# Moving the dense tiles around the attention's exponential, and VectorE's addition into the picks

## The chip, the cores and the metric

The program runs on one core of one Trainium2 chip. A core has five engines with instruction queues of their own: TensorE (PE, matmuls; its weight loads are the rows PEld), VectorE (DVE), ScalarE (ACT), GpSimd (POOL) and SyncE (SP). Each works its queue off in order; semaphores join them. The metric is the device time of one execution in microseconds (us). Three executions of the kernel before took 14849.8, 14818.39 and 14837.24 us, a median of 14837.24 us. A fourth was profiled.

## The reference

The program is a tower of eight layers over 4 x 2048 tokens of width 64; the last is the product-key attention that the change touches. Cut to it:

```python
q = (x @ Wq).reshape(b, n, HEADS, DIM) * DIM ** (-0.5)          # 8 heads of 64
kv_scores, indices = _pk(x, Wq_pk, pk_keys)                     # top 16 of 64 x 64 keys, softmax
k = jnp.einsum('bnhk,bnhkd->bnhd', kv_scores, keys_table[ind])
v = jnp.einsum('bnhk,bnhkd->bnhd', kv_scores, values_table[ind])
sim = jnp.where(causal, jnp.einsum('bihd,bjhd->bhij', q, k), neg)
attn = jax.nn.softmax(sim, axis=-1)
out = jnp.einsum('bhij,bjhd->bhid', attn, v)
return out.transpose(0, 2, 1, 3).reshape(b, n, HEADS * DIM) @ Wo
```

So every token picks, for every head, 16 of 4096 table rows by the sum of two key scores, averages them with softmax weights into a key and a value of its own, and a causal attention over 2048 such tokens follows. The result is added to the stream `h`.

## The kernel before

The layer is `mix_heads` (blocks named `l3m_` in the profile). It works on quads: 512 tokens (4 tiles of 128) of one batch entry and one head, 128 in all. One loop of 537 sub-steps, written out by each engine for itself, does one tile of several stages at once; a quad takes four sub-steps. The order of an engine's instructions is the order of the Python code of its block; there is no scheduler behind it. Three kinds of work run side by side in a sub-step.

**Picks.** VectorE finds the top 16 of one tile: `top` (the two lists of 16), `top_pairs` (the 16 best sums), then `rank` or `decode`. It also makes the row maxima of the attention scores (`peak`) and adds the finished attention output to `h` (`scale`, L2663 and L2666).

**Values of the table.** For five heads of eight the 16 rows are fetched by GpSimd's gathers (L2244) and weighted by ScalarE's copies (`part_up`, L2424, 10 in a sub-step). For the other three heads, the dense ones, no gather is made: the softmax weights of all 4096 rows are built for 512 tokens, 128 rows at a time. Such a piece is a *dense tile*; there are 1536, three in each of 512 sub-steps. A dense tile `k` goes through one PSUM buffer, DX, in a strict sequence:

- `level` (PE, L2323): one matmul into DX
- `lift` (ACT, L2463): V from DX
- `cross` (PE, L2329 three times, and L2330): four matmuls, DX again
- `grow` (ACT, L2467): W = exp(DX)
- `blend` (PE, L2339): W times the table's rows, added up in `acc`

The helper `onward(k)` is `blend(k - 1)` followed by `level(k)`; both wait for `grow(k - 1)`.

**Attention.** Sub-step `s` attends tile `n = s - 24`: `attend` is ScalarE's exponential of the score row (L2450), 128 to 2048 columns wide; `scores(n + 1)` (PE, L2296) writes the next row into the same PSUM tile S, so it waits until that exponential has read it. The row is then turned in chunks of 512 columns: `flip` (PE, L2303), `take_flip` (ACT, L2459), `mixing` (PE, L2313). A tile has 1, 2, 3 or 4 chunks; each count belongs to 128 of the 512 tiles. The first `mixing` of a tile also waits for VectorE's addition of the tile before (`pe.wait_ge(scaled, n)`). In every fourth sub-step `make` builds the next quad's keys and values, with ScalarE's `take_made`.

497 sub-steps have both an attention tile and dense tiles; 15 have dense tiles alone, ahead of the first attention, and the last 15 have attention alone.

Of the kernel before, what the change touches and what calls it, by code (L numbers as in the profile page):

```python
# [2101 lines left out]
def mix_heads(nc, table, h, hT, ident, ones, wsim, iota, wq, wo, mask, lanes, sel, counts, push, least):  # L2102
# [21 lines left out]
    def pieces(s):  # L2124

        k = RATE * (s - PIECES_FROM)
        return list(range(max(k, 0), min(k + RATE, TILES * DQ)))
# [22 lines left out]
    for s in range(STEPS):  # L2150
# [3 lines left out]
        n = tile_at(s)  # L2154
# [11 lines left out]
    with Scope(nc, "l3m") as u:  # L2166
# [85 lines left out]
        def _(pe):  # L2252
# [73 lines left out]
            def cross(k):  # L2326
                pe.wait_ge(lifted, k + 1)
                for i, x in enumerate((high, mid, tail)):
                    pe.matmul(DX[:], sel[:, k % TILES, :], x[:, k // TILES % 2, :], start=(i == 0), stop=False)  # L2329
                pe.matmul(DX[:], push[:], V[:], start=False, stop=True).then_inc(crossed, 1)  # L2330
# [11 lines left out]
            def onward(k):  # L2342
                if k >= 1:
                    blend(k - 1)
                level(k)
# [17 lines left out]
            for s in range(STEPS):  # L2363
                n, nxt = tile_at(s), tile_at(s + 1)
                todo = pieces(s)
                p, t = pick_at(s + 1)
                if t == 0:
                    similarities(p)
                if todo:
                    onward(todo[0])  # L2370
                elif pieces(s - 1):
                    blend(TILES * DQ - 1)
                if nxt is not None:
                    scores(nxt)
                chunks = depth[n] // 4 + 1 if n is not None else 0
                if n is not None:
                    pe.wait_ge(expd, n + 1)
                for c in range(max(chunks, len(todo))):
                    if c < chunks:
                        flip(n, c)  # L2380
                    if c < len(todo):
                        cross(todo[c])
                    if c < chunks:
                        mixing(n, c)
                    if c + 1 < len(todo):
                        onward(todo[c + 1])
                if made_at(s):
                    make(*made_at(s))
                if dense_picked(s, 5) is not None:
                    turn_dense(dense_picked(s, 5))  # L2390
                if dense_picked(s, 7) is not None:
                    spread_inverse(dense_picked(s, 7))

        @block.scalar
        def _(act):
# [19 lines left out]
            def part_up(some):  # L2415
                for k in some:
                    unit, j = k // TOPK, k % TOPK
                    g, t = unit // QUAD, unit % QUAD
                    if j == 0:
                        act.wait_ge(shared, g + 1)  # L2420
                        if unit >= 2:
                            act.wait_ge(summed, unit - 1)
                        act.wait_ge(*arrived(unit))
                    copy = act.activation(spread[:, unit % 2, :, j], got[:, unit % GOT, j, :], ACT.Copy,  # L2424
                                          scale=weight[:, g % RING, t, j:j + 1])
                    if j == TOPK - 1:
                        copy.then_inc(parted, 1)
# [15 lines left out]
            def attend(n):  # L2443
                act.wait_ge(peaked, n + 1)
                if n >= 1:
                    act.wait_ge(mixed, chunk0[n])
                if n >= 2:
                    act.wait_ge(scaled, n - 1)
                to = (depth[n] + 1) * P
                act.activation(prob[:, 0:to], S[:, 0:to], ACT.Exp,  # L2450
                               bias=nmax[:, n % 2:n % 2 + 1], accum_out=psum[:, n % 2:n % 2 + 1]).then_inc(expd, 1)
# [9 lines left out]
            def lift(k):  # L2461
                act.wait_ge(levelled, k + 1)
                act.activation(V[:], DX[:], ACT.Relu, bias=least[:], scale=-1.0).then_inc(lifted, 1)  # L2463

            def grow(k):
                act.wait_ge(crossed, k + 1)
                act.activation(W[:], DX[:], ACT.Exp).then_inc(grown, 1)  # L2467
# [26 lines left out]
            for s in range(STEPS):  # L2494
                n, todo = tile_at(s), pieces(s)
                mine, share = copies(s), -(-COPIES // 4)
                p, t = pick_at(s + 1)
                if t == 0:
                    take_similar(p)
                if n is not None:  # L2500
                    attend(n)
                if todo:
                    lift(todo[0])
                part_up(mine[0:share])
                chunks = depth[n] // 4 + 1 if n is not None else 0
                for c in range(max(chunks, len(todo))):
                    if c < chunks:
                        take_flip(n, c)
                    if c < len(todo):
                        grow(todo[c])  # L2510
                    part_up(mine[(c + 1) * share:(c + 2) * share])
                    if c + 1 < len(todo):
                        lift(todo[c + 1])
                part_up(mine[(max(chunks, len(todo)) + 1) * share:])
                if made_at(s):
                    take_made(*made_at(s), (tile_at(s + 2) // QUAD) % 2)
                p, t = pick_at(s - 1)
                if t == QUAD - 1:
                    weigh(p)
                if dense_picked(s, 5) is not None:  # L2520
                    take_dense(dense_picked(s, 5))
                if dense_picked(s, 6) is not None:
                    round_left(dense_picked(s, 6))
                if dense_picked(s, 7) is not None:
                    take_inverse(dense_picked(s, 7))

        @block.vector
        def _(dve):
# [148 lines left out]
            for s in range(STEPS):  # L2677
                n = tile_at(s)
                todo = pieces(s)
                done = [(i, k // TILES - 1) for i, k in enumerate(todo) if k and k % TILES == 0]  # L2680
                if not todo and pieces(s - 1):
                    done = [(0, DQ - 1)]
                when, held = done[0] if done else (None, None)
                if n is not None:
                    peak(n)
                if when == 0:
                    store(held)
                before = tile_at(s - 1)
                if before is not None:
                    scale(before)  # L2690
                p, t = pick_at(s - 2)
                if t == QUAD - 1:
                    share(p)
                p, t = pick_at(s)
                kind, g = picks[p] if p is not None else (None, None)
                d = dense_picked(s, 6)
                if d is not None:
                    dve.wait_ge(highd, d + 1)
                    dve.tensor_tensor(shown[:], shown[:], high[:, d % 2, :], ALU.subtract).then_inc(leftd, 1)
                d = dense_picked(s, 7)  # L2700
                if d is not None:
                    dve.wait_ge(midd, d + 1)
                    dve.tensor_tensor(tail[:, d % 2, :], shown[:], mid[:, d % 2, :], ALU.subtract).then_inc(taild, 1)  # L2703
                if kind:
                    dve.drain()
                    if t == 0:
                        dve.wait_ge(t_taken, T_at["sim", p] + 1)
                    top(t, p % 2)
                if when == 1:
                    store(held)  # L2710
                if kind:
                    top_pairs(kind, t, p % 2)
                if kind == "d":
                    if t == 0 and g:
                        dve.wait_ge(t_made, T_at["ranks", g - 1] + 1)
                    rank(t, 0)
                elif kind and t == QUAD - 1:
                    dve.drain()
                    decode(g, p % 2, 0)
                if when is not None and when >= 2:  # L2720
                    store(held)
                unit = unit_summed(s)
                if unit is not None:
                    sum_up(unit)
                if kind == "d":
                    rank(t, 1)
                    if t == QUAD - 1:
                        dve.drain()
                        centre(g, p % 2)
                elif kind and t == QUAD - 1:  # L2730
                    decode(g, p % 2, 1)
# [142 lines left out]
```

## Time and profile before

| | |
|---|---|
| the profiled execution | 14807.74 us (its span: 14806.0 us, 136705 instructions) |
| median of three others | 14837.24 us |
| TensorE busy | 10223.7 us, 69% of the span |
| VectorE busy | 9620.4 us, 65% |
| ScalarE busy | 6826.5 us, 46% |
| GpSimd busy | 6995.4 us, 47% |
| mean granted TensorE clock | 0.817 of full speed |

The layer in question fills the last three fifths of the span: the first exponential of its attention starts at 6108.5 us, the last one at 14772.6 us. In a timeline a row begins with its start and its duration; the bracket at its end is how long the engine stood still ahead of an instruction and which instruction ended that. Matmuls overlap, and a matmul's row includes its way through the array, so that a pause of the engine is somewhat longer than the idle time shown.

### The profile page before, as it was taken

How to read it: one execution, taken by the hardware profiler on the slowest of the kernel's cores; microseconds unless marked ns; L12 is line 12 of the kernel's file. 1: busy time of each engine (PE TensorE's matmuls, PEld its weight loads, DVE VectorE, ACT ScalarE, POOL GpSimd, SP SyncE). 2: the span in 40 equal slices, each digit the busy share in tenths (PEclk: the TensorE clock that was granted, in tenths of full speed). 3: DMA queues.
4: the chain of work that ended last, by engine and by line, in shares of the span. 5: the costliest groups of instructions: out<-in, count | busy, mean ns of one | idle time of the engine just before them, and what ended most of it. 6: DMA issues, size and time to landing. Idle time of an engine off the chain costs nothing.

```text
span 14806.0 us, 136705 instructions
## 1 busy us (share of the span) xinstructions
PE 10223.7 (69%) x38012; PEld 5294.3 (36%) x38012; DVE 9620.4 (65%) x22115; ACT 6826.5 (46%) x13997; POOL 6995.4 (47%) x5868
## 2 busy tenths in 40 slices
PE   1565555555546563788878888888787878787877
PEld 0352222122232131244444444444444444444444
DVE  3333888888847847666666666666666666766661
ACT  0112433333310021566666666666656666666663
POOL 3000667677700000655555655655556565656561
PEclk9555777777757775899888889989989898989896
DMA  1000222222200000111111111111111111111110
GB/s 24 0 14 3 98 97 108 95 109 107 108 12 14 13 6 19 46 44 38 46 40 43 42 43 37 46 40 47 40 42 41 43 42 44 41 43 43 41 42 16
DMA packets 288953, 672.57 MB, mean 45 GB/s; under 512 B 114114, under 2 KB 170993, under 8 KB 253786
## 3 DMA queue, kind: packets, MB, share of 16 engines
q0 software_dynamic: 168448, 338.54, 8.8%
q1 hardware_dynamic: 119818, 326.20, 6.5%
q8 instruction: 269, 4.41, 0.1%
q14 instruction: 418, 3.42, 0.1%
HBM read 647.53 MB, written 8.42 MB: 44 GB/s over the span
## 4 chain that ended last, share of the span: by engine, by line
PE 39%; ACT 11%; DVE 5%; issue 4%; DVEq 2%; ACTq 0%
PE l3m_acc L2339 8%; PE l3m_DX L2329 8%; PE l3m_S L2296 7%; PE l3m_O L2313 6%; ACT l3m_V L2463 4%; PE l3m_T L2303 3%; PE l3m_DX L2330 2%; ACT l3m_prob L2450 2%; PE l3m_DX L2323 2%; ACT l3m_W L2467 2%; PE l3m_T L2262 1%; PE l3m_T L2283 1%; PE l3m_T L2270 1%; DVEq L2583 1%; ACT l3m_spread L2424 1%
## 5 line engine op out<-in xcount | busy, mean ns | idle before, releaser
L2244 POOL DMA_INDIRECT l3m_got<-in_l_table,l3m_row x5120 | 5044.4, 985 | 3658.0 <-issue 1494.9
L2339 PE MATMUL l3m_acc<-l3m_W,l3m_values 128*128 128x512 f32 x3072 | 1864.0, 691 | 293.5 <-ACT l3m_W L2467 289.9
L2424 ACT ACTIVATE l3m_spread<-l3m_got,l3m_weight 128x128 f32<-128x128 f32 x5120 | 1927.0, 493 | 41.2 <-issue 41.0
L2467 ACT ACTIVATE l3m_W<-l3m_DX 128x512 f32<-128x512 f32 x1536 | 917.2, 597 | 1171.1 <-PE l3m_DX L2330 1169.1
L2463 ACT ACTIVATE l3m_V<-l3m_DX,l3k_least 128x512 bf16<-128x512 f32 x1536 | 1052.2, 685 | 672.8 <-PE l3m_DX L2323 671.2
L1262 POOL TENSOR_TENSOR m_mul<-m_st,m_wide_c 128x2048 f32<-128x2048 f32 x256 | 1157.4, 4521 | 150.0 <-DVE m_st L1415 143.7
L2329 PE MATMUL l3m_DX<-l3m_high,l3k_sel 128*128 128x512 bf16 x1536 | 634.1, 413 | 621.5 <-ACT l3m_V L2463 621.5
L2459 ACT ACTIVATE l3m_probT<-l3m_T 128x512 f32<-128x512 f32 (+3 forms) x1280 | 678.9, 530 | 800.7 <-PE l3m_T L2303 795.5
L2666 DVE SCALAR_TENSOR_TENSOR tower_h<-l3m_O,l3m_pinv,tower_h 128x64 f32<-128x64 f32 x512 | 145.4, 284 | 1349.2 <-PE l3m_O L2313 1332.2
L1295 PE MATMUL m_W<-m_mul,tower_ident 128*128 128x512 f32 (+1 forms) x1536 | 835.0, 665 | 206.5 <-POOL m_mul L1262 205.6
L1308 PE MATMUL m_W<-m_split,l1a_sel 128*128 128x512 bf16 x1024 | 373.9, 455 | 767.1 <-DVE m_st L1415 754.8
L2313 PEld LDWEIGHTS l3m_O<-l3m_vo_g,l3m_probT 128*128 128x128 f32 x5440 | 763.4, 204 | 241.3 <-ACT l3m_probT L2459 157.8
L2313 PE MATMUL l3m_O<-l3m_vo_g,l3m_probT 128*128 128x64 f32 x5440 | 772.2, 285 | 59.1 <-ACT l3m_probT L2459 58.3
L2303 PE MATMUL l3m_T<-tower_ident,l3m_prob 128*128 128x128 f32 x4352 | 796.8, 304 | 2.2 <-ACT l3m_prob L2450 2.2
L2303 PEld LDWEIGHTS l3m_T<-tower_ident,l3m_prob 128*128 128x128 f32 x4352 | 568.2, 156 | 597.0 <-issue 551.0
L2296 PE MATMUL l3m_S<-l3m_kvT_g,l3m_qT 64*128 64x512 f32 (+3 forms) x1600 | 563.7, 693 | 286.0 <-ACT l3m_prob L2450 285.4
L2646 DVE TENSOR_REDUCE l3m_kv<-l3m_spread 128x128 f32<-128x2048 f32 x320 | 727.4, 2273 | 8.3 <-ACT l3m_spread L2424 8.1
L2657 DVE TENSOR_REDUCE l3m_nmax<-l3m_S 128x1 f32<-128x128 f32 (+15 forms) x512 | 661.3, 1292 | 39.4 <-issue 0.7
L2339 PEld LDWEIGHTS l3m_acc<-l3m_W,l3m_values 128*128 128x128 f32 x3072 | 500.1, 205 | 521.3 <-ACT l3m_W L2467 460.9
L2450 ACT ACTIVATE l3m_prob<-l3m_S,l3m_nmax 128x128 f32<-128x128 f32 (+15 forms) x512 | 592.2, 1157 | 159.1 <-DVE l3m_nmax L2657 133.4
L1405 DVE TENSOR_TENSOR m_W<-m_dtx,m_W 128x1024 f32<-128x1024 f32 x512 | 618.5, 1208 | 22.0 <-PE m_W L1308 21.4
L2323 PE MATMUL l3m_DX<-l3m_ranksT,l3k_sel 128*128 128x512 bf16 x1536 | 622.5, 405 | 1.7 <-DVE l3m_tail L2703 1.7
(677 smaller groups left out, 20209.2 us busy)
## 6 DMA issues: line engine op xcount, KB each, us to landing
m_wide_c<-l1a_c SPq DMA_DIRECT2D x256, 1024.0 KB, 4.7
l3m_got<-in_l_table,l3m_row POOLq DMA_INDIRECT x5120
l3m_values<-in_l_table SPq DMA_DIRECT2D x48, 512.0 KB, 4.0
l0i_img<-in_l_x SPq DMA_DIRECT2D x4, 1024.0 KB, 8.2
l2r_x<-l2a_hT SPq DMA_DIRECT2D x8, 512.0 KB, 5.4
qp_inw<-in_q_inw SPq DMA_DIRECT2D x1, 2336.0 KB, 7.9
l_kept<-l0t_xt,l0t_row POOLq DMA_INDIRECT x128, 2.2
l1a_c<-m_mul SPq DMA_DIRECT2D x16, 128.0 KB, 2.6
```

The source lines that it names most:

```text
L1262: pool.tensor_tensor(mul[:, k % 2], st[:, k % 2], wide_c[:, k % CRING], ALU.mult).then_inc(multiplied, 1)
L2244: pool.indirect_dma_start(got[:, unit % GOT, j, :], None, table, bass.IndirectOffsetOnAxis(ap=row[:, unit // QUAD % RING, unit % QUAD, j:j ...
L2296: last = pe.matmul(S[:, c * CH:hi], qT[k:k + D, slot, t * P:(t + 1) * P], kvT[kind][k:k + D, c * CH:hi], start=True, stop=True)
L2303: last = pe.transpose(T[:, (a % 4) * P:(a % 4 + 1) * P], prob[:, a * P:(a + 1) * P], ident[:])
L2313: last = pe.matmul(O[:, n % 2 * D:(n % 2 + 1) * D], probT[:, (chunk0[n] + c) % 2, (a % 4) * P:(a % 4 + 1) * P], vo[kind][:, a, :], start=( ...
L2323: pe.matmul(DX[:], sel[:, k % TILES, :], ranksT[:, k // TILES % 2, :], start=True, stop=True).then_inc(levelled, 1)
L2329: pe.matmul(DX[:], sel[:, k % TILES, :], x[:, k // TILES % 2, :], start=(i == 0), stop=False)
L2339: pe.matmul(acc[:], values[:, tile, :], W[:], start=(tile == 0), stop=(tile == TILES - 1)).then_inc(blended, 1)
L2424: copy = act.activation(spread[:, unit % 2, :, j], got[:, unit % GOT, j, :], ACT.Copy, scale=weight[:, g % RING, t, j:j + 1])
L2450: act.activation(prob[:, 0:to], S[:, 0:to], ACT.Exp, bias=nmax[:, n % 2:n % 2 + 1], accum_out=psum[:, n % 2:n % 2 + 1]).then_inc(expd, 1)
L2463: act.activation(V[:], DX[:], ACT.Relu, bias=least[:], scale=-1.0).then_inc(lifted, 1)
L2467: act.activation(W[:], DX[:], ACT.Exp).then_inc(grown, 1)
```

## The change

TensorE and ScalarE get a new order within a sub-step, and VectorE's `scale` moves. Nothing is added or removed.

```diff
 # TensorE
                 if todo:
                     onward(todo[0])
+                    cross(todo[0])
...
-                for c in range(max(chunks, len(todo))):
+                for c in range(max(chunks, 2 * len(todo) - 2)):
                     if c < chunks:
                         flip(n, c)
-                    if c < len(todo):
-                        cross(todo[c])
+                    if c < 2 * len(todo) - 2:
+                        (cross if c % 2 else onward)(todo[c // 2 + 1])
                     if c < chunks:
                         mixing(n, c)
-                    if c + 1 < len(todo):
-                        onward(todo[c + 1])
 # ScalarE
-                if n is not None:
-                    attend(n)
                 if todo:
                     lift(todo[0])
                 part_up(mine[0:share])
+                if todo:
+                    grow(todo[0])
+                if n is not None:
+                    attend(n)
...
-                    if c < len(todo):
-                        grow(todo[c])
+                    if c < 2 * len(todo) - 2:
+                        (grow if c % 2 else lift)(todo[c // 2 + 1])
                     part_up(mine[(c + 1) * share:(c + 2) * share])
-                    if c + 1 < len(todo):
-                        lift(todo[c + 1])
 # VectorE
-                if before is not None:
-                    scale(before)
...
                     top(t, p % 2)
+                if before is not None:
+                    scale(before)
```

So the first dense tile of a sub-step runs from `blend` to `cross` (TensorE) and from `lift` to `grow` (ScalarE) ahead of the exponential; the other two are spread over up to four turns of the loop over chunks, half a tile in each.

TensorE, the sub-step that attends a row of 1408 columns (three chunks), before. `l3m_DX` is the dense tile's buffer, `l3m_S` the score row, `l3m_T` the flips, `l3m_O` the mixing, `l3m_acc` the blend:

```order
L2323 MATMUL l3m_DX<-l3m_ranksT,l3k_sel 128x512
L2296 MATMUL l3m_S<-l3m_kvT_g,l3m_qT 128x512 x3
L2303 MATMUL l3m_T<-tower_ident,l3m_prob 128x128 x4
L2329 MATMUL l3m_DX<-l3m_high,l3k_sel 128x512
L2329 MATMUL l3m_DX<-l3m_mid,l3k_sel 128x512
L2329 MATMUL l3m_DX<-l3m_tail,l3k_sel 128x512
L2330 MATMUL l3m_DX<-l3m_V,l3k_push 128x512
L2313 MATMUL l3m_O<-l3m_vo_g,l3m_probT 128x64 x4
L2339 MATMUL l3m_acc<-l3m_W,l3m_values 128x512
L2323 MATMUL l3m_DX<-l3m_ranksT,l3k_sel 128x512
L2303 MATMUL l3m_T<-tower_ident,l3m_prob 128x128 x4
```

The same sub-step of the changed kernel, from the same `level` on:

```order
L2323 MATMUL l3m_DX<-l3m_ranksT,l3k_sel 128x512
L2329 MATMUL l3m_DX<-l3m_high,l3k_sel 128x512
L2329 MATMUL l3m_DX<-l3m_mid,l3k_sel 128x512
L2329 MATMUL l3m_DX<-l3m_tail,l3k_sel 128x512
L2330 MATMUL l3m_DX<-l3m_V,l3k_push 128x512
L2296 MATMUL l3m_S<-l3m_kvT_g,l3m_qT 128x512 x3
L2303 MATMUL l3m_T<-tower_ident,l3m_prob 128x128 x4
L2339 MATMUL l3m_acc<-l3m_W,l3m_values 128x512
L2323 MATMUL l3m_DX<-l3m_ranksT,l3k_sel 128x512
L2313 MATMUL l3m_O<-l3m_vo_g,l3m_probT 128x64 x4
L2303 MATMUL l3m_T<-tower_ident,l3m_prob 128x128 x4
```

The four matmuls of `cross` have moved ahead of the score matmuls and the flips, and the next `blend` and `level` ahead of the mixing.

ScalarE in that sub-step, before (`l3m_prob` is the exponential, `l3m_V` the lift, `l3m_W` the growth, `l3m_spread` a weighted copy, `l3m_probT` a flip taken):

```order
L2450 ACTIVATE l3m_prob,l3m_psum<-l3m_S,l3m_nmax 128x1408
L2463 ACTIVATE l3m_V<-l3m_DX,l3k_least 128x512
L2424 ACTIVATE l3m_spread<-l3m_got,l3m_weight 128x128 x3
L2459 ACTIVATE l3m_probT<-l3m_T 128x512
L2467 ACTIVATE l3m_W<-l3m_DX 128x512
```

And in the changed kernel (its lines are numbered one less):

```order
L2462 ACTIVATE l3m_V<-l3m_DX,l3k_least 128x512
L2423 ACTIVATE l3m_spread<-l3m_got,l3m_weight 128x128 x3
L2466 ACTIVATE l3m_W<-l3m_DX 128x512
L2449 ACTIVATE l3m_prob,l3m_psum<-l3m_S,l3m_nmax 128x1408
L2458 ACTIVATE l3m_probT<-l3m_T 128x512
```

The exponential, first in the sub-step until now, stands behind the lift, three copies and the growth.

VectorE at the start of a sub-step, before (`l3m_nmax` is the row maximum of `peak`, `l3m_pinv` and `tower_h` are `scale`):

```order
L2657 TENSOR_REDUCE l3m_nmax<-l3m_S 128x1
L2663 RECIPROCAL l3m_pinv<-l3m_psum 128x1
L2666 SCALAR_TENSOR_TENSOR tower_h<-l3m_O,l3m_pinv,tower_h 128x64
L2534 MAX l3m_best<-l3m_sim 128x8 x2
L2537 MAX_INDEX l3m_where<-l3m_best,l3m_sim 128x8
```

And in the changed kernel, at the end of `top` of the same sub-step:

```order
L2541 MAX l3m_best<-l3m_rest 128x8 x2
L2544 MAX_INDEX l3m_where<-l3m_best,l3m_rest 128x8 x2
L2545 TENSOR_TENSOR l3m_pair<-l3m_best 128x256
L2663 RECIPROCAL l3m_pinv<-l3m_psum 128x1
L2666 SCALAR_TENSOR_TENSOR tower_h<-l3m_O,l3m_pinv,tower_h 128x64
L2552 MAX l3m_final<-l3m_pair 128x8
```

The addition has moved behind the first lists of the picks.

## Rows read from the trace of the kernel before

**Rows 1.** Busy time by stretch: us, then busy us of each engine, PEclk, DMA.

```profile
6108.00:14516.00 8408.00, 6840.22 (x28626) 3657.99 (x28627) 5457.39 (x17418) 5253.95 (x12062) 4896.49 (x4974) 0.90 0.16 42
```

**Rows 2.** Waits, whole span: engine line waited for, us in total, times, longest us.

```profile
DVE tower_h L2666 <- PE l3m_O L2313: 1332.2, 286, 14.2
...
PE l3m_DX L2329 <- ACT l3m_V L2463: 621.5, 1037, 6.7
...
PE l3m_S L2296 <- ACT l3m_prob L2450: 416.2, 336, 4.2
...
PE l3m_acc L2339 <- ACT l3m_W L2467: 289.9, 507, 0.8
```

**Rows 3.** The exponential's group on the page: busy us, mean ns of one, idle.

```profile
L2450 ACT ACTIVATE l3m_prob<-l3m_S,l3m_nmax 128x128 f32<-128x128 f32 (+15 forms) x512 | 592.2, 1157 | 159.1 <-DVE l3m_nmax L2657 133.4
```

**Rows 4.** TensorE's timeline of a one-chunk sub-step: start us, us, instruction, idle before.

```profile
10052.26 1.13 PE L2339 MATMUL l3m_acc<-l3m_W,l3m_values 128*128 128x512 f32 x2 [0.69 <-ACT l3m_W L2467]
10053.22 0.38 PE L2323 MATMUL l3m_DX<-l3m_ranksT,l3k_sel 128*128 128x512 bf16 x1
10054.38 0.39 PE L2329 MATMUL l3m_DX<-l3m_high,l3k_sel 128*128 128x512 bf16 x1 [0.78 <-ACT l3m_V L2463]
...
10055.04 0.38 PE L2330 MATMUL l3m_DX<-l3m_V,l3k_push 128*128 128x512 bf16 x1
10056.11 1.12 PE L2339 MATMUL l3m_acc<-l3m_W,l3m_values 128*128 128x512 f32 x2 [0.69 <-ACT l3m_W L2467]
...
10058.01 0.91 PE L2296 MATMUL l3m_S<-l3m_kvT_g,l3m_qT 64*128 64x384 f32 x2 [0.56 <-ACT l3m_prob L2450]
...
10060.83 1.12 PE L2339 MATMUL l3m_acc<-l3m_W,l3m_values 128*128 128x512 f32 x2 [0.30 <-ACT l3m_W L2467]
```

**Rows 5.** TensorE's timeline of a two-chunk sub-step.

```profile
10019.32 0.39 PE L2329 MATMUL l3m_DX<-l3m_high,l3k_sel 128*128 128x512 bf16 x1 [0.45 <-ACT l3m_V L2463]
...
10023.23 0.39 PE L2329 MATMUL l3m_DX<-l3m_high,l3k_sel 128*128 128x512 bf16 x1 [0.78 <-ACT l3m_V L2463]
```

**Rows 6.** ScalarE's timeline of the stretch of rows 4.

```profile
10053.64 0.69 ACT L2463 ACTIVATE l3m_V<-l3m_DX,l3k_least 128x512 bf16<-128x512 f32 x1 [0.46 <-PE l3m_DX L2323]
10055.46 0.60 ACT L2467 ACTIVATE l3m_W<-l3m_DX 128x512 f32<-128x512 f32 x1 [1.13 <-PE l3m_DX L2330]
10055.95 0.50 ACT L2424 ACTIVATE l3m_spread<-l3m_got,l3m_weight 128x128 f32<-128x128 f32 x1
...
10057.41 0.46 ACT L2450 ACTIVATE l3m_prob<-l3m_S,l3m_nmax 128x256 f32<-128x256 f32 x1
10057.76 0.19 ACT L2450 ACTIVATION_READ_ACCUMULATOR l3m_prob<-l3m_S,l3m_nmax 128x1 f32 x1
...
10058.43 1.09 ACT L2424 ACTIVATE l3m_spread<-l3m_got,l3m_weight 128x128 f32<-128x128 f32 x3
```

**Rows 7.** VectorE's timeline at the start of a sub-step.

```profile
10040.91 0.28 DVE L2666 SCALAR_TENSOR_TENSOR tower_h<-l3m_O,l3m_pinv,tower_h 128x64 f32<-128x64 f32 x1 [1.09 <-PE l3m_O L2313]
10041.29 0.35 DVE L2534 MAX8 l3m_best<-l3m_sim 128x8 f32<-128x64 f32 x2
...
10043.49 0.41 DVE L2545 TENSOR_TENSOR l3m_pair<-l3m_best 128x256 f32<-128x256 f32 x1
```

**Rows 8.** Busy time in three stretches around a fall of the clock (columns as in rows 1).

```profile
10046.00:10056.00 10.00, 6.92 (x23) 2.29 (x23) 6.16 (x14) 6.80 (x17) 6.58 (x7) 1.00 0.13 35
...
10066.00:10069.00 3.00, 0.26 (x3) 0.13 (x3) 2.87 (x2) 0.98 (x2) 2.39 (x3) 1.00 0.20 44
10069.00:10079.00 10.00, 9.31 (x23) 4.03 (x21) 8.76 (x35) 4.85 (x12) 7.56 (x9) 0.51 0.18 46
```

**Rows 9.** TensorE's timeline in that stretch.

```profile
10068.76 0.39 PE L2329 MATMUL l3m_DX<-l3m_high,l3k_sel 128*128 128x512 bf16 x1 [2.74 <-ACT l3m_V L2463]
...
10070.91 2.08 PE L2339 MATMUL l3m_acc<-l3m_W,l3m_values 128*128 128x512 f32 x2 [0.69 <-ACT l3m_W L2467]
...
10078.91 1.36 PE L2339 MATMUL l3m_acc<-l3m_W,l3m_values 128*128 128x512 f32 x2
```

More of the change, by code:

```diff
@@ L2504, in _ @@
                 part_up(mine[0:share])
+                if todo:
+                    grow(todo[0])
+                if n is not None:
+                    attend(n)
                 chunks = depth[n] // 4 + 1 if n is not None else 0
-                for c in range(max(chunks, len(todo))):
+                turns = max(chunks, 2 * len(todo) - 2)
+                for c in range(turns):
                     if c < chunks:
                         take_flip(n, c)
-                    if c < len(todo):
-                        grow(todo[c])
+                    if c < 2 * len(todo) - 2:
+                        (grow if c % 2 else lift)(todo[c // 2 + 1])
                     part_up(mine[(c + 1) * share:(c + 2) * share])
-                    if c + 1 < len(todo):
-                        lift(todo[c + 1])
-                part_up(mine[(max(chunks, len(todo)) + 1) * share:])
+                part_up(mine[(turns + 1) * share:])
                 if made_at(s):
```

## The prediction

> **What bounds the kernel now.** I read the stretch view first. In the 8408 us from the first exponential to the last dense tile [rows 1] TensorE is busy 6840 us (81%), VectorE 65%, ScalarE 62%, and TensorE's granted clock is 0.90: the two levels are 1.2 and 2.4 GHz, so a fifth of that time, 2 x (1 - 0.90) = 20%, is spent at the lower one. The stretch holds the 497 sub-steps that the change reorders, 16.9 us each, with 3.4 us of slow clock in each.
>
> Then the waits [rows 2]. VectorE's longest, 1332 us ahead of the addition to `h`, looks like the prize. It is not: what VectorE delivers to the other engines is the row maximum, and the exponential waited for it only 133.4 us in all [rows 3]. VectorE stands still because it is early. TensorE's own waits are what ends a sub-step: 621.5 us for the lift, 416.2 us for the exponential ahead of the scores, 289.9 us for the growth [rows 2]; over 512 sub-steps 1.21, 0.81 and 0.57 us each.
>
> Then the timeline, for what a dense tile costs when nothing else fills it. `blend` and `level` take from 10052.26 to 10053.60; TensorE pauses 0.78 us for the lift, runs `cross` from 10054.38 to 10055.42, pauses 0.69 us for the growth [rows 4]. The period is 56.11 - 52.26 = 3.85 us with 1.47 us of pause. The attention's work on TensorE is what fills these pauses where it stands in them: with a flip behind `level` the lift's pause is 0.45 instead of 0.78 us [rows 5].
>
> **The change, part by part.** No instruction is added or dropped; matmuls, copies and exponentials keep their durations. What changes is which pause has something in it.
>
> *The first lift.* Until now the score matmuls and a flip stood between `level(0)` and `cross(0)`; now `cross(0)` follows at once. ScalarE takes the lift 0.04 us after `level` ends and needs 0.69 us [rows 6], so TensorE pauses the 0.78 us of an unfilled tile [rows 4]. From 0: **+0.78 us**.
>
> *The exponential.* Before, ScalarE ran it first in the sub-step, beside `blend` and `level`, and the scores waited 0.81 us. Now it stands behind the growth of the same tile, and the next thing in TensorE's queue, `scores`, needs it, as does the flip behind that. So growth and exponential lie open one after the other: growth starts 0.04 us after `cross` ends (10055.42 to 10055.46), the next ScalarE instruction 0.49 us later (10055.95), the exponential is 1.157 us in the mean [rows 3] and its successor overlaps it by 0.11 us (10057.41 + 0.46 against 10057.76), its accumulator read takes 0.19 us, and the scores start 0.06 us behind it (10058.01) [rows 4, 6]. 0.04 + 0.49 + 1.05 + 0.19 + 0.06 = 1.83 us, against 0.81: **+1.02 us**. The three copies between lift and growth (1.09 us [rows 6]) hide under `cross` (1.04 us [rows 4]). VectorE's lateness is already inside the 0.81.
>
> *The loop.* The other two tiles are spread better: `mixing` and a flip now stand behind `level(1)`, a mixing behind each further half. With two to four chunks the second lift's pause goes (0.45 us, three quarters of the sub-steps), with three or four the third's (0.45, half of them): 0.34 + 0.23 = 0.57 us. Of the growths' 0.57 us I let a third go, 0.20 us, where two chunks and more put a mixing behind the second tile's; but with three chunks the last growth loses the mixing that covered it, 0.69 x 1/4 = 0.17 us back. I take **-0.60 us**. The bounds: nothing, and all of 1.21 + 0.57 = 1.78 us. With one chunk, little is left to put into the pauses, which speaks for the lower half.
>
> *The addition to `h`.* It moves behind `top`, which takes from 10041.29 to 10043.90, 2.6 us [rows 7]. Behind it on VectorE wait the rest of the picks; on TensorE the first `mixing` waits for it. Between the row maximum and that mixing lie exponential and read (1.35 us), scores, flip, `blend` and `level` (at least 0.91 and 1.34 us [rows 4]), 3.6 us against 2.6 + 0.28: no wait. VectorE's 1332 us shrink, to no one's gain. **0**; if the cover is gone, see below.
>
> *The clock.* Now there are two pauses, 0.78 and 1.83 us, with one `cross` between, in every sub-step. The trace shows both outcomes: with pauses of 0.78 and 0.69 us the clock stays at 1.00, while after 2.74 us of pause it falls, and the next 10 us run at 0.51 [rows 8, 9]. Price: the cold sub-step took 10078.91 - 10070.91 = 8.00 us from first to second `blend` [rows 9], the warm one 10060.83 - 10056.11 = 4.72 us [rows 4] with one block of 128 columns less (about 0.35 us, an estimate from its scores, flip and mixing). 2.9 us for 10 us, 0.29 per slow microsecond. How many sub-steps fall is not to be read from before. Ends: slow time stays at 3.4 us a sub-step (0), or each has its 10.2 us (+6.8 x 0.29 = 1.97 us). I take the middle, 6.8 us: **+1.00 us**.
>
> [...]
>
> **The sum.** 0.78 + 1.02 - 0.60 = 1.20 us, x 497 = 596 us; clock 1.00 x 497 = 497 us. On the profiled execution's 14807.7 us that is 15,901 us. It ran 29.5 us below the median of the three timed runs, so the forecast for a median is 15,930 us. With the clock at its ends: 15,434 and 16,412 us.
>
> **The rivals.**
>
> *The pauses without the clock* (slower too): TensorE's rounds stay dense behind the scores, slow time keeps its 3.4 us. For it: the loop's second half has fewer pauses than now. Against: 0.78 and 1.83 us nearly together. 15,430 us.
>
> *The loop fills everything* (faster). Place: the turns of the loop over chunks. If the half tiles meet a mixing or a flip in every turn, all 1.78 us go, and the balance of pauses is 1.80 - 1.78, about nothing; with a denser second half the slow clock may shrink as well, by half 3.4 x 0.29 / 2 = 0.49 us. 14,837 + 10 - 245 = 14,600 us. It decides from the point where the loop gives back more than 1.80 us. For it: with four chunks today's pauses are few and flips, mixings and half tiles alternate. Against: a quarter of the sub-steps has one chunk, another two, and their last lift and growth stay open.
>
> *The addition comes late* (slower still): where VectorE reaches the row maximum only when ScalarE wants it, `top` could hold the first mixing. If it cost 2.6 us in each of the 286 sub-steps in which VectorE waited there [rows 2], 744 us more, 16,670 us. Against: the 3.6 us of cover, and VectorE's earliness.
>
> *Nothing moves*: the chain of a sub-step is the three dense tiles, whose links are the same, and the waits only change names: 14,840 us. Against: growth and exponential are now added, where they ran beside matmuls.
>
> **How the numbers follow.** The forecast 55%, pauses without clock 25%, late addition 6%, loop fills everything 9%, nothing moves 5%. The likeliest case's own range is 15,430 to 16,410 us. The range for 8 in 10 leaves out the faster case, no change and half of the late addition: 15,250 (a loop that gives back twice 0.60 us and an unmoved clock come to 15,140 us; I stop short of it) to 16,400 us. Faster by over 0.2%, about what a measurement here can tell from no change: 0.09; within it 0.03; slower 0.88.
>
> **What would show it.** In the profile after: TensorE's wait for the lift stands at 0.78 us ahead of the first `cross` of each sub-step; the scores' wait for the exponential rises from 416 to about 1.83 x 497 = 910 us; the waits for lift and growth of the other two tiles fall by some 0.6 us a sub-step; VectorE's wait ahead of the addition falls well below 1332 us with no gain; the granted clock of the stretch drops from 0.90 to about 0.81 (6.8 us of 18 to 19). The step on the loop is wrong if the waits for lift and growth nearly vanish; that on the clock if the stretch stays at 0.88 or more; that on the addition if the mixing waits for VectorE's addition. The whole is wrong if the scores' wait does not rise.

## The result: 7.6% slower

The changed kernel takes 15957.95 us (median; 15925.81 to 15969.67), the kernel before beside it 14838.04 us: a ratio of 1.0757, with a 95% interval of 1.0741 to 1.0774. The forecast was 15930 us in a range of 15250 to 16400. The profiled execution has a span of 15965.2 us, 1159 us more than the 14806.0 of before.

The stretch from the first exponential to the last dense tile, in the columns of [rows 1]:

```profile
6110.00:15671.00 9561.00, 7422.00 (x28623) 3816.29 (x28623) 5469.26 (x17399) 5303.22 (x12058) 4876.51 (x4975) 0.83 0.14 37
```

It has grown from 8408 to 9561 us, so nearly the whole loss is in it. TensorE ran the same matmuls and was busy with them for 7422 us instead of 6840: 582 us more. The granted clock fell from 0.90 to 0.83; the slow time, which is the time at the lower of the two levels, is 2 x (1 - 0.83) x 9561 = 3251 us against 2 x (1 - 0.90) x 8408 = 1682 us. The row rounds the clock to two digits; with all digits of the clock in the two traces the slow times are 3307 and 1669 us, 1638 us more. VectorE's, ScalarE's and GpSimd's busy times have hardly moved.

The waits (columns as in [rows 2], to whose four rows the second to the fifth answer):

```profile
DVE l3m_S L2653 <- PE l3m_S L2296: 1028.5, 233, 18.4
...
PE l3m_S L2296 <- ACT l3m_prob L2449: 942.2, 511, 3.0
...
PE l3m_DX L2329 <- ACT l3m_V L2462: 715.3, 962, 6.7
...
DVE tower_h L2666 <- PE l3m_O L2313: 424.8, 131, 14.2
...
PE l3m_acc L2339 <- ACT l3m_W L2466: 307.0, 483, 0.8
...
PE l3m_O L2313 <- ACT l3m_probT L2458: 34.1, 53, 0.7
```

The row of before that answers to the last one:

```profile
PE l3m_O L2313 <- ACT l3m_probT L2459: 97.7, 174, 0.7
```

The scores' wait for the exponential rose from 416.2 to 942.2 us, in 511 places now, 1.84 us each. The wait for the lift rose by 94, that for the growth by 17 us; the mixing's wait for a flip taken fell from 97.7 us before to 34.1. Together 573 us. With the 582 us of longer matmuls that is 1155 of the 1159 us. VectorE, as busy as before in a stretch that is 1153 us longer, waits more than before, and in another place: the wait ahead of the addition fell by 907 us, the one ahead of the row maximum, for the scores, rose by 808 us (from 220.2 to 1028.5).

One sub-step on TensorE, a row of nine blocks (three chunks):

```profile
6549.37 1.02 PE L2339 MATMUL l3m_acc<-l3m_W,l3m_values 128*128 128x512 f32 x2
6550.23 0.38 PE L2323 MATMUL l3m_DX<-l3m_ranksT,l3k_sel 128*128 128x512 bf16 x1
6551.39 0.39 PE L2329 MATMUL l3m_DX<-l3m_high,l3k_sel 128*128 128x512 bf16 x1 [0.78 <-ACT l3m_V L2462]
...
6552.05 0.38 PE L2330 MATMUL l3m_DX<-l3m_V,l3k_push 128*128 128x512 bf16 x1
6554.32 4.63 PE L2296 MATMUL l3m_S<-l3m_kvT_d,l3m_qT 64*128 64x512 f32 x6 [1.89 <-ACT l3m_prob L2449]
6558.88 1.12 PE L2303 MATMUL l3m_T<-tower_ident,l3m_prob 128*128 128x128 f32 x4
6559.79 1.92 PE L2339 MATMUL l3m_acc<-l3m_W,l3m_values 128*128 128x512 f32 x2
...
6564.24 0.38 PE L2329 MATMUL l3m_DX<-l3m_high,l3k_sel 128*128 128x512 bf16 x1
...
6566.14 1.02 PE L2339 MATMUL l3m_acc<-l3m_W,l3m_values 128*128 128x512 f32 x2
...
6568.16 0.39 PE L2329 MATMUL l3m_DX<-l3m_high,l3k_sel 128*128 128x512 bf16 x1 [0.61 <-ACT l3m_V L2462]
...
6569.89 1.13 PE L2339 MATMUL l3m_acc<-l3m_W,l3m_values 128*128 128x512 f32 x2 [0.69 <-ACT l3m_W L2466]
```

Both opened pauses stand there, 0.78 us ahead of the first `cross` and 1.89 us ahead of the scores. Behind them TensorE runs without a pause past the second tile's lift (6564.24) and growth (6566.14); the third tile still waits for its lift, 0.61 us, and the next sub-step's `blend` for its growth, 0.69 us. But the `blend` at 6559.79 takes 1.92 us, and the one at 6566.14, 1.02. ScalarE's side of the second pause:

```profile
6552.47 0.60 ACT L2466 ACTIVATE l3m_W<-l3m_DX 128x512 f32<-128x512 f32 x1 [0.15 <-PE l3m_DX L2330]
6552.96 1.22 ACT L2449 ACTIVATE l3m_prob<-l3m_S,l3m_nmax 128x1152 f32<-128x1152 f32 x1
6554.06 0.20 ACT L2449 ACTIVATION_READ_ACCUMULATOR l3m_prob<-l3m_S,l3m_nmax 128x1 f32 x1
```

Growth, exponential and read, one behind the other, with nothing for TensorE to do. And the clock of these stretches:

```profile
6544.00:6553.00 9.00, 7.65 (x46) 4.82 (x44) 4.79 (x27) 6.14 (x14) 6.87 (x8) 1.00 0.21 53
6554.00:6564.00 10.00, 9.68 (x24) 5.63 (x25) 1.79 (x2) 2.53 (x7) 7.56 (x9) 0.50 0.20 53
6564.00:6574.00 10.00, 6.97 (x32) 3.26 (x30) 2.24 (x17) 7.71 (x23) 7.56 (x9) 1.00 0.36 99
```

At 2.4 GHz until the two pauses, 1.2 GHz right behind them, for ten microseconds in which TensorE is busy 97% of the time, then back. This pattern is that of [rows 8], now at the head of a sub-step. It is not this sub-step alone: from 2 to 4 us behind the start of the scores the granted clock is 0.62 in the mean over 495 sub-steps, where the kernel before has 0.85; from 8 to 10 us behind it, 0.96 and 0.97.

### The profile page after: what moved, and what is told of

It reads as the page before. It is cut to its first block, busy times and chain, and to the rows that moved or that the text cites. A ratio compares the mean times of both kernels' runs of the same rounds, so it can differ in the third digit from the quotient of the medians.

```text
span 15965.2 us, 136705 instructions
## 1 busy us (share of the span) xinstructions
PE 10811.7 (68%) x38012; PEld 5453.2 (34%) x38012; DVE 9635.2 (60%) x22115; ACT 6878.1 (43%) x13997; POOL 6974.3 (44%) x5868
## 4 chain that ended last, share of the span: by engine, by line
PE 46%; ACT 12%; issue 3%; DVE 2%; DVEq 1%; ACTq 0%
PE l3m_acc L2339 11%; PE l3m_S L2296 8%; PE l3m_DX L2329 7%; PE l3m_O L2313 6%; PE l3m_T L2303 4%; ACT l3m_V L2462 4%; ACT l3m_prob L2449 4%; PE l3m_DX L2323 2%; PE l3m_DX L2330 2%; ACT l3m_W L2466 2%; PE l3m_T L2262 1%; PE l3m_T L2283 1%; PE l3m_T L2270 1%; ACT l3m_qT L2431 0%; PE l3m_T L2276 0%
## 5 line engine op out<-in xcount | busy, mean ns | idle before, releaser
L2339 PE MATMUL l3m_acc<-l3m_W,l3m_values 128*128 128x512 f32 x3072 | 2054.8, 757 | 307.4 <-ACT l3m_W L2466 307.0
L2296 PE MATMUL l3m_S<-l3m_kvT_g,l3m_qT 64*128 64x512 f32 (+3 forms) x1600 | 714.3, 858 | 590.0 <-ACT l3m_prob L2449 590.0
L2329 PE MATMUL l3m_DX<-l3m_high,l3k_sel 128*128 128x512 bf16 x1536 | 627.6, 409 | 715.8 <-ACT l3m_V L2462 715.3
L2303 PE MATMUL l3m_T<-tower_ident,l3m_prob 128*128 128x128 f32 x4352 | 902.6, 335 | 2.2 <-ACT l3m_prob L2449 2.2
L2296 PE MATMUL l3m_S<-l3m_kvT_d,l3m_qT 64*128 64x512 f32 (+1 forms) x960 | 637.4, 816 | 352.2 <-ACT l3m_prob L2449 352.2
L2303 PEld LDWEIGHTS l3m_T<-tower_ident,l3m_prob 128*128 128x128 f32 x4352 | 630.4, 181 | 462.4 <-issue 460.0
L2653 DVE TENSOR_TENSOR l3m_S<-l3m_S,l3k_mask 128x128 f32<-128x128 f32 x512 | 151.1, 295 | 1029.1 <-PE l3m_S L2296 1028.5
L2339 PEld LDWEIGHTS l3m_acc<-l3m_W,l3m_values 128*128 128x128 f32 x3072 | 577.1, 234 | 552.6 <-ACT l3m_W L2466 489.2
L2323 PE MATMUL l3m_DX<-l3m_ranksT,l3k_sel 128*128 128x512 bf16 x1536 | 673.8, 439 | 1.7 <-DVE l3m_tail L2701 1.7
L1405 DVE TENSOR_TENSOR m_W<-m_dtx,m_W 128x1024 f32<-128x1024 f32 x512 | 618.5, 1208 | 22.0 <-PE m_W L1308 21.4
```

The source lines that it names most:

```text
L2296: last = pe.matmul(S[:, c * CH:hi], qT[k:k + D, slot, t * P:(t + 1) * P], kvT[kind][k:k + D, c * CH:hi], start=True, stop=True)
L2303: last = pe.transpose(T[:, (a % 4) * P:(a % 4 + 1) * P], prob[:, a * P:(a + 1) * P], ident[:])
L2323: pe.matmul(DX[:], sel[:, k % TILES, :], ranksT[:, k // TILES % 2, :], start=True, stop=True).then_inc(levelled, 1)
L2339: pe.matmul(acc[:], values[:, tile, :], W[:], start=(tile == 0), stop=(tile == TILES - 1)).then_inc(blended, 1)
```

## The experiments

The theory: the opened lift and exponential cost some 570 us as pauses and as much again by the clock; VectorE's addition has no part in it. The rivals: the addition holds the first mixing; the spread of the half tiles is part of the loss; the clock only goes along with the pauses and costs nothing of its own.

**The two parts alone.** The order of TensorE and ScalarE changed, the addition at its old place:

```diff
+                if before is not None:
+                    scale(before)
                 p, t = pick_at(s - 2)
...
                     top(t, p % 2)
-                if before is not None:
-                    scale(before)
```

> The changed order of TensorE and ScalarE with VectorE's addition back at its old place, ahead of the picks. Theory (the opened lift and exponential, and the clock, are all of the loss; VectorE is early and its order is off the path): the same as the changed kernel within 0.3%, 15910 to 16010 us, with VectorE's wait ahead of the addition back above 1000 us. Rival (the late addition holds the first mixing, part of the loss): clearly faster than 15958 us, by 100 us or more.

Measured: 15961.39 us, ratio 1.0756 (1.0732 to 1.078). The same as the changed kernel, with the wait back:

```profile
DVE tower_h L2666 <- PE l3m_O L2313: 1666.4, 341, 14.2
```

1666 us of waiting on VectorE instead of 425, and the same time: it was never on the path. The whole loss is the order of TensorE and ScalarE, and with it comes most of VectorE's new wait ahead of the row maximum, 773.0 us here.

The kernel before with the addition moved:

```diff
                 before = tile_at(s - 1)
-                if before is not None:
-                    scale(before)
...
                     top(t, p % 2)
+                if before is not None:
+                    scale(before)
```

> The kernel before with nothing changed but VectorE's addition, moved behind the first lists of the picks. Theory: VectorE's 1332 us of waiting shrink, the time stays at 14838 us within 0.3%; at most the 133 us in which the exponential waited for the row maximum can be won (14700). Rival (the late addition holds the mixing): slower by 100 us or more. Rival (VectorE's waiting was a cost): faster by several hundred us.

Measured: 14903.12 us, ratio 1.0055 (1.0036 to 1.0073). Slower, a little, which the theory had not. One reason is in the waits:

```profile
PE l3m_O L2313 <- DVE tower_h L2666: 63.7, 68, 1.9
```

In the old order the first mixing follows the exponential more closely, and 68 times it did wait for the late addition, 63.7 us, a wait that the kernel before has not. It is not the whole account: the waits for the lift and the growth fell by 26 us. In the stretch TensorE's idle time rose by 35 us net and its busy time by 57 us, with 116 us more of slow time (1785 us against 1669); what brought that slow time is not shown. In the changed kernel the same wait is 1.0 us, 5 times: there `blend` and `level` stand between. So the late addition costs a little in the other order; it has no share in the 1159 us.

**Head and loop apart.** The changed kernel with the exponential and the scores back at the head, the half tiles still spread over the turns:

```diff
 # TensorE
                     onward(todo[0])
-                    cross(todo[0])
...
                     scores(nxt)
+                if todo:
+                    cross(todo[0])
 # ScalarE
+                if n is not None:
+                    attend(n)
                 if todo:
                     lift(todo[0])
...
                     grow(todo[0])
-                if n is not None:
-                    attend(n)
```

> The changed kernel with the exponential back at the head of ScalarE's sub-step and the scores back ahead of the first cross on TensorE; the half tiles stay spread over the turns of the loop. Theory: the head's 1.80 us a sub-step go, the loop's gain of about 0.6 us stays but for 0.35 us at the first growth, behind which a flip alone now stands: 14838 - 0.25 x 497 = 14710 us, less what the clock gives back, 14500 to 14750 us; waits for the exponential back near 416 us, granted clock of the stretch 0.90 or more. Rival (the spread of the half tiles costs too): above 14838 us.

Measured: 14596.9 us, ratio 0.984 (0.9818 to 0.9862): 1361 us less than the changed kernel, and faster than before.

```profile
PE l3m_acc L2339 <- ACT l3m_W L2467: 413.9, 843, 0.8
PE l3m_S L2296 <- ACT l3m_prob L2450: 390.0, 320, 4.8
PE l3m_DX L2329 <- ACT l3m_V L2463: 350.2, 484, 6.7
```

```profile
6108.00:14308.00 8200.00, 6855.06 (x28633) 3568.30 (x28633) 5453.83 (x17391) 5237.60 (x12064) 4898.62 (x4960) 0.89 0.17 43
```

The lift's wait is 271 us below [rows 2], the growth's 124 us above, the exponential's as before. The spread of the half tiles is a gain, and the head, that is the first tile whole ahead of the exponential and the scores, costs more than the whole loss. The clock did not rise (0.89, from 0.90) and TensorE is as long busy (6855 us, from 6840): the gain is pauses alone.

The opposite: the head as changed, the other two tiles in the old order.

```diff
-                for c in range(max(chunks, 2 * len(todo) - 2)):
+                for c in range(max(chunks, len(todo))):
                     if c < chunks:
                         flip(n, c)
-                    if c < 2 * len(todo) - 2:
-                        (cross if c % 2 else onward)(todo[c // 2 + 1])
+                    if 0 < c < len(todo):
+                        cross(todo[c])
                     if c < chunks:
                         mixing(n, c)
+                    if c + 1 < len(todo):
+                        onward(todo[c + 1])
```

> The first dense tile whole ahead of the exponential as in the changed kernel, but the other two in the order of before (cross between flip and mixing, blend and level behind the mixing). Theory: the head's 1.80 us stay, the loop's 0.6 us are lost, and the first mixing has nothing between its flip and itself, about 0.8 us more: 15958 + 1.4 x 497 = 16650 us, 16300 to 16900 with the clock. Rival (the loop's new order is part of the loss): below 15958 us.

Measured: 17742.1 us, ratio 1.198 (1.1939 to 1.202): the sign as expected, the size not; some 840 us beyond the range given.

```profile
6106.00:17421.00 11315.00, 8629.83 (x28621) 4232.35 (x28621) 5461.05 (x17393) 5305.54 (x12056) 4838.81 (x4974) 0.73 0.12 31
```

```profile
PE l3m_DX L2329 <- ACT l3m_V L2464: 923.0, 1376, 6.7
...
PE l3m_O L2313 <- ACT l3m_probT L2460: 416.6, 666, 0.7
```

TensorE's busy time is 1208 us above the changed kernel's, at a clock of 0.73; the waits explain the smaller part, 546 us of idle time more (11315.00 - 8629.83 against 9561.00 - 7422.00). With the old loop behind the new head TensorE waits for a lift 1376 times instead of 962 and for a flip taken 666 times instead of 53, and the clock stays low for longer: from 6 to 8 us behind the start of the scores it is 0.62 in the mean over the sub-steps, where the changed kernel has 0.90. So the two parts do not add up: against the kernel before in the same runs the loop alone is 237 us faster and the head alone 2908 us slower, and both together are 1120 us slower.

**The clock by itself.** Matmuls whose result nobody reads, put into the two opened pauses of the changed kernel, two ahead of the first `cross`, four ahead of the scores:

```diff
+            def idle_work(n, count):
+                if n is None:
+                    return
+                fresh_T("flip", n, 0)
+                for _ in range(count):
+                    pe.matmul(T[:], sel[:, 0, :], sel[:, 0:4, :].rearrange("p t k -> p (t k)"),
+                              start=True, stop=True)
...
                     onward(todo[0])
+                    idle_work(n, 2)
                     cross(todo[0])
+                    idle_work(n, 4)
```

> The changed kernel with matmuls that nobody reads in the two opened pauses: two of 512 bf16 columns ahead of the first cross and four ahead of the scores, into the flips' PSUM bank, 994 x 3 = some 3000 more matmuls. They need 0.43 and 0.86 us at the full clock, less than the pauses. Theory (about half of the loss is the slower clock that the pauses bring, 588 us more of matmul time): the granted clock rises from 0.83 to 0.90 or more and the time falls to 15400 to 15650 us although the engine has more to do. Rival (the loss is the pauses alone, the clock only goes with them): 15958 us or more.

Measured: 15033.88 us, ratio 1.0133 (1.0112 to 1.0155). Some 3000 matmuls more, and 924 us less than the changed kernel; more than I had expected.

```profile
6134.00:14761.00 8627.00, 7101.94 (x31025) 3692.51 (x31599) 5460.83 (x17391) 5298.36 (x12057) 4874.18 (x4959) 0.94 0.15 41
```

The row is that of the stretch again. It has 2976 weight loads more than the changed kernel's, but only 2402 matmuls more: some matmul records are missing in this trace. The dependences are those of the changed kernel, but for a wait of the added matmuls for their PSUM buffer; the pauses are filled, and the clock is 0.94. That shows that the clock's share is a cost of its own: the rival that it only goes along with the pauses is out. Slow time fell to 2 x (1 - 0.94) x 8627 = 1035 us (990 us with all digits, 2317 us less), and the span by 909 us (15965.2 to 15056.3), 0.39 us for each slow microsecond. Not all of the 924 us belong to the change, since 0.94 is better than the 0.90 of before.

**The exponential alone.** The changed kernel with ScalarE's exponential first again, TensorE's order as changed:

```diff
+                if n is not None:
+                    attend(n)
                 if todo:
                     lift(todo[0])
...
                     grow(todo[0])
-                if n is not None:
-                    attend(n)
```

> The changed kernel with the exponential alone put back to the head of ScalarE's sub-step; TensorE's order stays changed. Theory (growth and exponential one after the other is 1.02 us of the 1.80 us): the exponential runs beside blend and level again and delays the first lift by about 0.8 us, the scores wait only for what is left; 507 us of pause less, with the clock 15050 to 15450 us. Rival (the place of the scores behind cross is what costs, whatever ScalarE does first): 15700 us or more.

Measured: 14899.26 us, ratio 1.0046 (1.0029 to 1.0062): 1059 us of the loss gone with the place of one instruction, more than the largest gain that I expected. The stretch, and the lift's wait:

```profile
6112.00:14619.00 8507.00, 6902.53 (x28106) 3597.12 (x28629) 5461.54 (x17391) 5273.27 (x12060) 4889.08 (x4960) 0.87 0.15 42
```

```profile
PE l3m_DX L2329 <- ACT l3m_V L2462: 1066.5, 956, 9.1
...
PE l3m_S L2296 <- ACT l3m_prob L2449: 24.8, 14, 2.4
```

The scores hardly wait any more, 24.8 us instead of 942.2, and the lift is waited for 351 us longer than in the changed kernel. By the rows of the stretch idle time fell by 535 us (from 9561.00 - 7422.00 to 8507.00 - 6902.53) and matmul time by 519. But 517 matmul records are missing in this trace (28106 against 28623, with as many weight loads), and a missing one counts as idle time. At 0.22 us each, the distance from one matmul of `cross` to the next, that is an estimate of some 110 us: idle time fell by about 650 us, more than the 507 of the expectation, and matmul time by about 410, as the clock went to 0.87. The rival, that the place of the scores behind `cross` costs whatever ScalarE does first, is out for the greater part of the head's cost, but not for all of it: the loop-only kernel differs from this one only in TensorE's order of scores and first `cross`, and it is 302 us faster (14596.9 us).

**Towards a better order.** The loop-only kernel, with the next tile's exponential moved ahead of the third growth of the sub-step before, where a tile has up to three chunks (`early(s)` says where):

```diff
-                if n is not None:
+                if n is not None and not early(s - 1):
                     attend(n)
...
                     part_up(mine[(c + 1) * share:(c + 2) * share])
+                    if c == 2 and early(s):
+                        attend(n + 1, ahead=True)
```

> The loop-only kernel, in which the next tile's exponential runs a sub-step earlier: on ScalarE behind the third lift and ahead of the third growth, wherever the tile has up to three chunks. Theory (the row maximum is there early enough, and ScalarE stands idle there while cross runs): the scores' wait of 390 us falls below 200, 14597 - 250 = 14350 us, 14200 to 14500. Rival (the exponential now holds the third growth, or VectorE is not early enough): 14597 us or more, with the wait for the growth or for the row maximum up by 200 us.

Measured: 14721.07 us, ratio 0.9937 (0.9918 to 0.9956). My expectation was wrong, the rival right:

```profile
PE l3m_acc L2339 <- ACT l3m_W L2472: 725.8, 900, 7.2
...
ACT l3m_prob L2455 <- DVE l3m_nmax L2665: 307.8, 109, 6.3
...
PE l3m_S L2296 <- ACT l3m_prob L2455: 174.9, 126, 4.8
```

The scores' wait fell by 215 us as planned, but the growth behind the exponential now holds the `blend`, 312 us more, and the exponential waits for VectorE 109 times, 307.8 us. The loop-only kernel has 73 such waits, 156.6 us. The wait went from one link of the chain to the next.

The loop-only kernel with the addition at its old place, the edit of the first experiment once more:

```diff
+                if before is not None:
+                    scale(before)
                 p, t = pick_at(s - 2)
...
                     top(t, p % 2)
-                if before is not None:
-                    scale(before)
```

> The loop-only kernel with VectorE's addition back ahead of the picks. Theory (in this order the first mixing stands far enough behind the row maximum, and VectorE is off the path): 14597 us within 0.4%, either way. Rival (the moved addition is what makes the loop-only kernel faster than before): 14700 us or more.

Measured: 14567.45 us, ratio 0.9822 (0.9803 to 0.9842), not to be told apart from the loop-only kernel by these intervals. The gain of that kernel is the new place of the dense tiles: the half tiles spread over the turns, with the first `cross` and growth ahead of them.

To it I added the unread matmuls, two ahead of the scores (where they stand ahead of `cross` again) and two ahead of each half tile in the turns without a chunk. `idle_work` takes here, as its second argument, how many of the tile's flips must have been taken before it:

```diff
+                    if todo:
+                        idle_work(n, 0, 2)
                     scores(nxt)
...
                     if c < 2 * len(todo) - 2:
+                        if c >= chunks:
+                            idle_work(n, chunks, 2)
                         (cross if c % 2 else onward)(todo[c // 2 + 1])
```

> The loop-only kernel with the old addition, and matmuls that nobody reads in the pauses it still has: two of 512 columns ahead of the scores, and two ahead of each half tile in the turns that have no chunk of the attention. Theory (slow clock costs 0.39 us per slow microsecond, as the run with matmuls in the two opened pauses gave: 909 us of time for 2317 us of slow clock): of the 1665 us of slow clock about half go, 14567 - 320 = 14250 us, 14100 to 14450. Rival (the added matmuls, 0.43 us a time, now stand in the way of work that was ready): 14567 us or more.

Measured: 14465.17 us, ratio 0.9756 (0.9736 to 0.9775): 2.4% faster than the kernel before, the fastest of these kernels, though just outside what I expected.

```profile
6108.00:14180.00 8072.00, 7038.71 (x31123) 3675.95 (x31124) 5452.10 (x17391) 5228.82 (x12058) 4893.45 (x4960) 0.94 0.16 44
```

The clock rose to 0.94. But against the loop-only kernel's row above TensorE's idle time is only 312 us less (8072.00 - 7038.71 from 8200.00 - 6855.06), while the 2490 matmuls more would take some 550 us at 0.22 us each, an estimate: part of them stood in the way. The same with three and four:

```diff
-                        idle_work(n, 0, 2)
+                        idle_work(n, 0, 3)
...
-                            idle_work(n, chunks, 2)
+                            idle_work(n, chunks, 4)
```

> The same with three matmuls ahead of the scores and four ahead of each half tile without a chunk. Theory: the clock rises further, but four matmuls (0.86 us at the full clock) are longer than the pauses of 0.69 and 0.78 us, so that what the clock gives is taken back: 14200 to 14600 us, no better than the run with two.

Measured: 14600.03 us, ratio 0.9847 (0.9827 to 0.9866), at a clock of 0.94 as well. The larger dose buys no more clock and costs 135 us.

## Why the forecast held, step by step

- *The first lift, +0.78 us.* Held: the row at 6551.39 has 0.78 us, and over the trace the first lift of a sub-step is waited for 0.79 us in the mean, 395 us in all, where the kernel before has 1 us in all. The lift's wait as a whole is 715.3 us; 621.5 + 388 for the new pauses less 294 in the loop.
- *The exponential, +1.02 us.* Held: 942.2 us in all against about 910, 1.84 us a time against 1.83. It is above all its place on ScalarE that costs: with the exponential first and TensorE's order unchanged, 1059 of the head's 1361 us went. The other 302 us are the place of scores and first `cross` on TensorE.
- *The loop, -0.60 us.* Held in its sum: lift -294, growth +17, flips taken -64, together -341 us, 0.69 us a sub-step. Its parts came out differently: the wait for the second tile's lift fell by 217 us (0.44 us a sub-step, 0.34 in the forecast), for the third's by 82 us (0.16 against 0.23), and the flips taken stood in no term. The loop-only kernel shows the gain alone; the rival that the loop fills everything failed, since the growth's wait did not fall.
- *The addition, 0.* Held for the changed order, where the mixing waited 1.0 us for it. The cover of 3.6 us that I gave belongs to that order; in the old one the cover is short 68 times, which I had not worked out.
- *The clock, +1.00 us.* This term was sized too low. The slow time came near the forecast, 3307 us, 6.7 us a sub-step, against 6.8; but the 6.8 was the middle between two ends, picked and not worked out, and its upper end of 10.2 us goes beyond what [rows 8] give, 2 x (1 - 0.51) x 10 = 9.8 us. That it came so near is luck in part. The price was too low: 0.29 us for a slow microsecond, from one pair of sub-steps, the cold one of which hid some of its own pauses under longer matmuls. Busy time rose by 582 us for 1638 us more of slow clock, 0.36 us; the unread matmuls gave 0.39. The term is 582 us instead of 497. The Trainium skill's page "TensorE: Matmul & The Clock Gate" (section "Loop structure matters more than you think") shows, as the bad loop nest, one with a long DMA wait between every matmul, whose matmuls run cold. The waits here are for ScalarE and short, 0.78 and 1.89 us in the sub-step above: it goes cold behind them and, in its dense second half, warm again. With the dense half undone (head only) the clock of the stretch is 0.73.

The profiled execution grew by 1159 us, against 1093 of the sum: the clock's term was 85 us too small, the exponential's 19, and the loop gave back 43 us more than I took. These errors partly cancel. The sum also took a profiled execution to lie 29.5 us below the median, and the changed kernel's lies 9 us above it. So the medians are 28 us apart instead of 66, which is luck in part. The rivals ended as follows. The pauses without the clock: out, by the run with unread matmuls. The late addition: out, by the order-only run. Nothing moves: out.

## What to carry to other kernels

Before a long instruction is moved behind other work because its input may be late, read how often it is late (here 133 us in all), and what the engine that needs its result has left to do meanwhile (here nothing). When pauses are opened in a matmul loop, count them twice, once as idle time and once for the matmuls behind them, which run at the lower clock; the second share was as large as the first here. Where an order mixes a gain and a loss, run its parts apart: the half of this change that spreads the tiles over the loop is worth 1.6% alone.

## What the runs showed of the hardware that I had not expected

Matmuls that nobody reads can pay: some 3000 of 512 columns took 924 us off the changed kernel (clock 0.83 to 0.94), and two at each remaining pause took 102 us off the best order (0.90 to 0.94). The dose matters: with three and four the clock stayed at 0.94 and the time rose by 135 us. Nor do the two opened pauses alone set the clock: the head-only kernel has the same two, and a loop that waits more often behind them, and ran at 0.73 where the changed kernel had 0.83.
